# Feed-forward weights staged in another order, the last transposes in idle banks, one operand for the gate weights, and first transposes per tile

**Profile.** The page is one execution under the profiler, slowest core; times in us unless marked ns, Lnnn a source line. Parts: engine busy times, 40 slices in busy tenths (PEclk is TensorE's granted clock), DMA queues, the critical chain, the costliest instruction groups (busy, mean ns, idle before and its releaser), DMA issues.

```text
span 740.8 us, 13857 instructions
## 1 busy us (share of the span) xinstructions
PE 679.4 (92%) x4480; PEld 525.6 (71%) x4480; DVE 499.9 (67%) x1726; ACT 504.7 (68%) x1450; POOL 256.7 (35%) x390
## 2 busy tenths in 40 slices
PE   4998999989999999899868967999989999999798
PEld 3776787767777777677656745777768776777586
DVE  6667676665766676666868785767896669664522
ACT  6678877667777678787888874776687657773110
POOL 3745554424464346622553516511221112000100
PEclk9999999999999999999999997999999999999899
DMA  9653523346331563446846593444364443510101
GB/s 318 166 143 87 134 64 73 87 113 186 86 85 44 150 189 83 100 107 188 212 115 172 121 286 85 100 100 107 73 174 98 115 99 94 143 36 1 57 1 57
DMA packets 52330, 86.12 MB, mean 116 GB/s; under 512 B 8612, under 2 KB 16804, under 8 KB 52260
## 3 DMA queue, kind: packets, MB, share of 16 engines
q1 hardware_dynamic: 52256, 85.25, 44.1%
HBM read 27.55 MB, written 7.34 MB: 47 GB/s over the span
## 4 chain that ended last, share of the span: by engine, by line
PE 77%; DVE 8%; ACT 6%; POOL 4%; issue 2%; DMA 1%; SPq 1%; POOLq 0%; DVEq 0%
PE m L511 15%; PE t L472 14%; PE m L512 14%; PE m L513 14%; PE pv L505 9%; PE s L457 8%; DVE probs L657 3%; ACT probs L877 2%; PE m L472 2%; POOL probs L989 1%; DVE prob L667 1%; ACT prob L886 1%; PE m L526 1%; DVE xT_lo L741 1%; ACT xT_hi L912 1%
## 5 line engine op out<-in xcount | busy, mean ns | idle before, releaser
L657 DVE CUSTOM_DVE_ANT_0 probs<-s,mask 128x128 f32<-128x128 f32 (+3 forms) x512 | 246.6, 483 | 137.3 <-PE s L457 134.6
L877 ACT ACTIVATE probs<-probs,negmax 128x128 f32<-128x128 f32 (+3 forms) x512 | 284.4, 558 | 50.9 <-DVE negmax L657 48.2
L457 PE MATMUL s<-stack 96*128 96x128 f32 (+3 forms) x512 | 199.0, 395 | 11.1 <-DVE negmax L657 7.8
L472 PE MATMUL t<-ident,probs 128*128 128x128 f32 x1105 | 196.8, 276 | 4.3 <-POOL probs L989 2.6
L989 POOL TENSOR_SCALAR probs<-probs,rsum 128x128 f32<-128x128 f32 (+3 forms) x256 | 133.2, 539 | 190.8 <-DVE rsum L671 190.8
L886 ACT ACTIVATE prob<-t 128x384 f32<-128x384 f32 (+1 forms) x226 | 121.1, 536 | 109.3 <-PE t L472 109.3
L472 PEld LDWEIGHTS t<-ident,probs 128*128 128x128 f32 x1105 | 140.5, 141 | 50.0 <-issue 5.9
L457 PEld LDWEIGHTS s<-stack 96*128 96x128 f32 x512 | 97.8, 191 | 24.7 <-issue 8.7
L667 DVE COPY prob<-t 128x128 f32<-128x128 f32 (+1 forms) x221 | 76.6, 347 | 35.0 <-PE t L472 33.9
L877 ACT ACTIVATION_READ_ACCUMULATOR probs<-probs,negmax 128x1 f32 x512 | 98.4, 192 | 0.0
L511 PE MATMUL m<-xT_hi,w_lo 128*128 128x512 f32 x192 | 78.5, 409 | 1.5 <-DVE xT_lo L723 0.9
(11 more groups left out here) (136 smaller groups left out, 1005.3 us busy)
## 6 DMA issues: line engine op xcount, KB each, us to landing
stack<-stage SPq DMA_DIRECT2D x384, 128.0 KB, 2.3
xt<-in_x SPq DMA_DIRECT2D x16, 256.0 KB, 4.1
xres<-in_x SPq DMA_DIRECT2D x4, 1024.0 KB, 5.9
kraw<-in_ctxT SPq DMA_DIRECT2D x16, 256.0 KB, 3.3
cv<-in_ctx SPq DMA_DIRECT2D x16, 256.0 KB, 3.1
x<-xres SPq DMA_DIRECT2D x3, 1024.0 KB, 4.6
res<-x SPq DMA_DIRECT2D x8, 256.0 KB, 6.5
out<-res SPq DMA_DIRECT2D x2, 1024.0 KB, 4.8
```

What stands on the lines that cost most here:

```text
L457: nc.tensor.matmul(score_tile(P, i), stack[0:RS, P % 2, h, 0, chunk(qb)], stack[0:RS, P % 2, h, 1, 0:N], start=True, stop=True).then_inc(s ...
L472: mm = nc.tensor.transpose(dst[:, chunk(qb - kb)], probs[:, (2 * P + h) % 3, OFF[qb] + PART * kb:OFF[qb] + PART * kb + PART], ident[:, :])
L657: nc.vector.tensor_tensor_reduce(probs[:, (2 * P + h) % 3, OFF[qb]:OFF[qb + 1]], score_tile(P, i), mask[:, T - N:T], -SCALE, BIG, ALU.add, ...
L877: nc.scalar.activation(tile, tile, ACT.Exp, bias=negmax[:, P % 2, h, qb:qb + 1], scale=-1.0, accum_out=total).then_inc(p_exp, 1)
```

**Timings so far.**

- median of 3 runs: 745.69 us (744.91 to 746.27)
- profiled execution: 742.88 us, of which the span is 740.8 us
- mean granted clock of TensorE: 0.986
- busy over the span: PE 679.4 us (92%), ACT 504.7 (68%), DVE 499.9 (67%), POOL 256.7 (35%)
- chain that ended last: PE 77%, DVE 8%, ACT 6%, POOL 4%
- 440 to 460 us: PE busy 11.38 of 20 us, granted clock 0.77
- 460 to 480 us: PE busy 19.16 of 20 us, granted clock 0.98
- 480 to 500 us: PE busy 20.00 of 20 us, granted clock 1.00
- 540 to 560 us: PE busy 17.62 of 20 us, granted clock 1.00
- 620 to 640 us: PE busy 17.36 of 20 us, granted clock 1.00
- 680 to 700 us: PE busy 15.31 of 20 us, granted clock 0.91

**Computes.**

```python
# B, T, D = 4, 512, 512; 16 heads of 32; all float32
def attn(x):                      # causal, projections with biases
    q, k, v = (heads(x @ w.T + b) for w, b in ((q_w, q_b), (k_w, k_b), (v_w, v_b)))
    p = softmax(where(causal, q @ k.T * 32 ** -0.5, -inf))
    return merge(p @ v) @ o_w.T + o_b
def xattn(q, c):                  # causal, no projections
    return merge(softmax(where(causal, heads(q) @ heads(c).T / sqrt(32), -10000.0)) @ heads(c))
def ffn(x):
    top, _ = top_k(x @ W_gate.T, 2)            # W_gate is 8 x 512
    return relu(x @ W_up.T) @ W_down.T + sum(softmax(top), -1, keepdims=True) * (x @ W_expert)
x = x + attn(layernorm(x))
x = x + xattn(layernorm(x), ctx)
x = x + ffn(layernorm(x))
```

**Patch.**

- The up weights are loaded first, the expert weights second and the down weights third, all into V1; before, the order was expert, up, down, and the up weights went through `f_xln`, the buffer of the feed-forward normalization. The steps in which GpSimd splits them, and what the first normalization waits for, change with it.
- The feed-forward slots of batches 2 and 3 start four slots later. The statistics and normalizations of cross-attention batch 2 move by 4 to 10 slots, and the transposition back after the last pair stands one slot earlier.
- The four FL transposes of the last batch go to four banks that the attention no longer uses, in one slot, row tile by row tile as they are normalized.
- The high and low gate weights (8 columns each) lie side by side in one 128-column operand. Two matmuls per chunk, by the low and by the high part of x, take the place of three, and VectorE adds the two groups of columns afterwards.
- At the start TensorE runs 24 transposes of the identity, the first rstd is computed in two halves of two row tiles, the biases have a semaphore of their own, ScalarE copies the first transposed rows before it splits the WK weights, and it splits WV and WO in the first two steps.

```diff
@@ -71,9 +71,10 @@
 NS, NTB = 3, 2
...
-FEED = tuple(PAIRS * (PAIRS * (f + B + 1) + 2) + 4 for f in range(B))
+WARM = 24
...
+FEED = tuple(PAIRS * (PAIRS * (f + B + 1) + 2) + 4 + 4 * (f // 2) for f in range(B))
@@ -103,7 +104,7 @@
     if j == B + 2:
-        return [z + 14, z + 15, z + 20, z + 21]
+        return [z + 24, z + 25, z + 28, z + 29]
@@ -114,6 +115,8 @@
         return [z + 2, z + 3, z + 5, z + 6]
+    if j == B + 2:
+        return [z + 32, z + 33, z + 36, z + 37]
@@ -160,7 +163,8 @@
         for m in range(KC):
-            put(("FL", f, m), 0, u + 1 + 2 * m, 1)
+            if f < B - 1:
+                put(("FL", f, m), 0, u + 1 + 2 * m, 1)
@@ -181,6 +185,10 @@
         ended.setdefault(z + 1, []).append(key)
+    for m in range(KC):
+        key = ("FL", B - 1, m)
+        bank_of[key] = 3 + m
+        ended.setdefault(feed_start(B - 1) + 2 + m, []).append(key)
@@ -254,8 +262,8 @@
         g_raw = sb("g_raw", [PART, KC, NE])
-        g_hi = sb("g_hi", [PART, KC, PART], F32R)
-        g_lo = sb("g_lo", [PART, KC, PART], F32R)
+        g_both = sb("g_both", [PART, KC, PART], F32R)
+        g_hi, g_lo = g_both[:, :, 0:NE], g_both[:, :, NE:2 * NE]
@@ -280,7 +288,7 @@
                prob[0], xres, V[1]]
-        f_raw = {UP: f_xln, EXPERT: V[1], DOWN: V[1]}
+        f_raw = {UP: V[1], EXPERT: V[1], DOWN: V[1]}
@@ -295,7 +303,7 @@
         f_hi_done, f_lo_done = sem("f_hi_done"), sem("f_lo_done")
-        small_in, made = sem("small_in"), sem("made")
+        small_in, bias_in, made = sem("small_in"), sem("bias_in"), sem("made")
@@ -303,6 +311,7 @@
         ln_stat, ln_mv, ln_eps, ln_rstd, ln_done = (sem(n) for n in ("ln_stat", "ln_mv", "ln_eps", "ln_rstd", "ln_done"))
+        first_eps, first_rstd = sem("first_eps"), sem("first_rstd")
@@ -318,6 +327,7 @@
                                                                                 "g_step", "e2_done"))
+        gate_low = sem("gate_low")
@@ -347,7 +357,7 @@
         def out_bank(key):
-            return [*m_bank, pv_bank][BANK_OF[key]]
+            return [*m_bank, pv_bank, *s_bank, *t_bank][BANK_OF[key]]
@@ -391,7 +401,7 @@
             for i, name in enumerate(("q_b", "k_b", "v_b")):
-                sp.dma_start(bias[:, i, :], dram[name]).then_inc(small_in, 16)
+                sp.dma_start(bias[:, i, :], dram[name]).then_inc(bias_in, 16)
@@ -426,14 +436,15 @@
                     sp.wait_ge(pv_done, NT * (SELF_AT[-1] + 1))
+                    load_weight("upT", UP)
+                if s == SELF_END + 3:
+                    sp.wait_ge(f_lo_done, KC)
...
-                if s == SELF_END + 3:
...
-                    load_weight("upT", UP)
...
-                if s == SELF_END + 3:
-                    sp.wait_ge(f_lo_done, KC)
+                if s == SELF_END + 6:
+                    sp.wait_ge(f_lo_done, 2 * KC)
@@ -572,18 +583,19 @@
                         pe.wait_ge(g_lo_done, 1)
-                    mm = three(dst, (g_hi[:, c, :], g_lo[:, c, :]), (xT_hi[:, c, :], xT_lo[:, c, :]), c)
+                    nc.tensor.matmul(dst, g_both[:, c, :], xT_lo[:, c, :], start=(c == 0), stop=False)
+                    mm = nc.tensor.matmul(dst, g_both[:, c, :], xT_hi[:, c, :], start=False, stop=(c == KC - 1))
...
-                        pe.wait_ge(f_lo_done, KC + c + 1)
+                        pe.wait_ge(f_lo_done, c + 1)
...
-                        pe.wait_ge(f_lo_done, c + 1)
+                        pe.wait_ge(f_lo_done, KC + c + 1)
@@ -612,6 +624,16 @@
+            def turn_last():
+                f = B - 1
+                for t in range(NT):
+                    pe.wait_ge(f_ln, NT * f + t + 1)
+                    for m in range(KC):
+                        dst = out_bank(("FL", f, m))
+                        mm = nc.tensor.transpose(dst[:, chunk(t)], f_xln[:, t, chunk(m)], ident[:, :])
+                        if t == NT - 1:
+                            mm.then_inc(fl_mm, 1)
@@ -620,6 +642,8 @@
             pe.wait_ge(made, 5)
+            for _ in range(WARM):
+                nc.tensor.transpose(pv_bank[:, 0:PART], ident[:, :], ident[:, :])
@@ -638,12 +662,14 @@
                         turn(s, i)
+                    if z == feed_start(B - 1) + 1:
+                        turn_last()
...
-                    if s % 2 == 0 and other(s // 2 - 1) and i == 4:
+                    if s % 2 == 0 and other(s // 2 - 1) and i == (4 if s < NP else 3):
@@ -699,8 +725,10 @@
-                if t == 0:
-                    dve.wait_ge(ln_rstd, j + 1)
+                if j == 0 and t % 2 == 0:
+                    dve.wait_ge(first_rstd, t // 2 + 1)
+                if j > 0 and t == 0:
+                    dve.wait_ge(ln_rstd, j)
@@ -714,7 +742,7 @@
                     if f == 0:
-                        dve.wait_ge(f_lo_done, 2 * KC)
+                        dve.wait_ge(o_mm, NT * B)
@@ -792,8 +820,10 @@
                     dve.wait_ge(gate_t, f + 1)
-                    nc.vector.tensor_copy(logits[:, :, :],
-                                          out_bank(("FG", f))[:, :].rearrange("p (t e) -> p t e", t=NT)[:, :, 0:NE])\
+                    both = out_bank(("FG", f))[:, :].rearrange("p (t e) -> p t e", t=NT)
+                    nc.vector.tensor_copy(logits[:, :, :], both[:, :, NE:2 * NE]).then_inc(gate_low, 1)
+                    dve.wait_ge(gate_low, f + 1)
+                    nc.vector.tensor_tensor(logits[:, :, :], both[:, :, 0:NE], logits[:, :, :], ALU.add)\
@@ -825,7 +855,7 @@
             dve.wait_ge(made, 5)
-            dve.wait_ge(small_in, 64)
+            dve.wait_ge(bias_in, 48)
@@ -850,7 +880,7 @@
                         c_recip(s // 2 - 1)
-                    if s % 2 == 0 and other(s // 2 - 1) and i == 5:
+                    if s % 2 == 0 and other(s // 2 - 1) and i == (5 if s < NP else 4):
@@ -942,24 +972,25 @@
             for c in range(KC):
-                split_hi(WK, c)
-            for c in range(KC):
...
-            for i in (WV, WO):
-                for c in range(KC):
-                    split_hi(i, c)
-            act.wait_ge(small_in, 64)
+            for c in range(KC):
+                split_hi(WK, c)
+            act.wait_ge(bias_in, 48)
...
-                    act.wait_ge(g_cleared, 2)
-                    nc.scalar.activation(g_hi[:, :, 0:NE], g_raw[:, :, :], ACT.Copy).then_inc(g_hi_done, 1)
+                    act.wait_ge(g_cleared, 1)
+                    nc.scalar.activation(g_hi, g_raw[:, :, :], ACT.Copy).then_inc(g_hi_done, 1)
...
+                    for w, step in ((WV, FIRST), (WO, FIRST + 1)):
+                        if s == step and i == NT:
+                            for c in range(KC):
+                                split_hi(w, c)
@@ -988,10 +1019,17 @@
+            def first_scale(half):
+                part = slice(2 * half, 2 * half + 2)
+                pool.wait_ge(ln_mv, 2 * half + 2)
+                nc.gpsimd.tensor_scalar(veps[:, part], mv[:, part, 1], EPS, None, ALU.add).then_inc(first_eps, 1)
+                pool.wait_ge(first_eps, half + 1)
+                nc.gpsimd.tensor_tensor(rstd[:, part], veps[:, part], neg_half[:, part], ALU.pow).then_inc(first_rstd, 1)
...
-                pool.wait_ge(ln_eps, j + 1)
+                pool.wait_ge(ln_eps, j)
@@ -1051,7 +1089,8 @@
                                     pattern=[[-1, PART]], channel_multiplier=1).then_inc(made, 1)
-            ln_scale(0)
+            for half in range(2):
+                first_scale(half)
@@ -1059,7 +1098,7 @@
                     split_lo(i, c, w_lo_done[i])
-            pool.wait_ge(small_in, 64)
+            pool.wait_ge(small_in, 16)
@@ -1070,7 +1109,7 @@
                 for j in range(1, 2 * B):
-                    if s == stats_slots(j)[-1] // PAIRS + 1:
+                    if s == stats_slots(j)[-1] // PAIRS + (j != B + 2):
@@ -1083,16 +1122,14 @@
                 if s == NPS - 8:
-                    nc.gpsimd.memset(f32(g_hi[:, :, :]), 0.0).then_inc(g_cleared, 1)
-                if s == NPS - 7:
-                    nc.gpsimd.memset(f32(g_lo[:, :, :]), 0.0).then_inc(g_cleared, 1)
+                    nc.gpsimd.memset(f32(g_both[:, :, :]), 0.0).then_inc(g_cleared, 1)
...
-                    nc.gpsimd.tensor_tensor(g_lo[:, :, 0:NE], g_raw[:, :, :], f32(g_hi[:, :, 0:NE]), ALU.subtract)\
+                    nc.gpsimd.tensor_tensor(g_lo, g_raw[:, :, :], f32(g_hi), ALU.subtract)\
...
-                for n, slot in enumerate((EXPERT, UP, DOWN)):
+                for n, slot in enumerate((UP, EXPERT, DOWN)):
...
-                        if s == SELF_END + 1 + ((0, 1, 1, 1), (3, 3, 4, 4), (5, 5, 6, 6))[n][c]:
+                        if s == SELF_END + 1 + ((0, 1, 1, 1), (4, 4, 5, 5), (7, 7, 8, 8))[n][c]:
```

**Estimate beforehand.** TensorE, busy 92% of the span, was taken to bound the kernel; 2.7 + 7.5 + 2.8 + 4.3 + 1.8 = 19.1 us gave 726.6, set to 728 us as the next wait takes part; range 720 to 736.

**Outcome.** The kernel now needs 1.7% less time.

The changed kernel takes 733.3 us (median of 4 runs, 730.95 to 735.38), against 745.65 us (4 runs, 744.91 to 746.27) before: a ratio of 0.9834, 95% interval 0.9803 to 0.9865. A later measurement beside its variants gave 731.72 us (5 runs, 730.52 to 733.47) against 745.04 us: 0.9825, interval 0.9810 to 0.9840. The forecast was 728 us in a range of 720 to 736. The profiled execution took 730.95 us, with a span of 729.1 us.

What follows compares the result with a forecast made beforehand.

Steps and rivals of the forecast that it cites:

- discount: Whole kernel: part of the summed gain will be taken by the next wait, so 728 us in place of 726.6.
- the wait for the up weights: First feed-forward normalization, rstd at 443.8 us, waits until 453.3 us; staging the up weights early removes that: about 7.5 us.
- the opening: Start of the kernel: first projection matmul, at 13.99 us before, comes 2.7 us earlier by tiles, raised clock and earlier copies.
- the later feed-forward slots: Tail: one more 2.8 us projection fills the hole ahead of the transposes; four empty batch 2 slots cost about 1: 1.8 net.
- the four banks: Tail: four idle banks and eight gate matmuls put the end of the gate near 700 us, from about 704.3: 4.3 us.
- what the start of another batch leaves idle: Restaging term: the same start of the next batch left TensorE 2.4 us idle (540 to 560 us), subtracted from the gain.
- its way to the other side: SyncE's wait for the expert split, ahead of down weights and stack loads, starves scores over 10 us: 748 us; slower 0.03.
- The gate: Gate matmuls: two per chunk in place of three take away 4 per batch, 0.23 us each, over three batches: 2.8 us.
- The tail: Last batch: gate ends near 700 us, 4.3 us gained; the half-step shift of feed-forward slots gains 1.8 us net.

**Why the prediction was right or wrong.**

The measured 733.3 us (731.7 on a second occasion) lies in the range of 720 to 736, and "faster" came true. The forecast gain was 19.1 us by its terms and 17.7 after a discount; the measured one is 12.3 to 13.3, so the range held and its middle did not. Of five terms, three were oversized (the wait for the up weights, the opening, the later feed-forward slots), and two came near, one of them for other reasons than those given.

**Main cause.** The kernel got faster because TensorE lost time in which it was idle or slow, in two places. One is the stretch from 426 to 493 us, 66.4 us before and 62.2 after: TensorE no longer waits 3.1 us for loads of stacked queries and keys that came behind two weight loads, and the first feed-forward normalization no longer waits 7.7 us for the up weights. The other is the last 122 us, now 6.5 us shorter, from four gate matmuls fewer in each of two batches, the four banks for the last transposes, the later feed-forward slots, and a TensorE that doesn't fall to a lower clock ahead of the last batch. With the old staging put back, and with it the old slots of the statistics of cross-attention batch 2, the first stretch took 65.9 us, both waits were back, and every later stretch stayed within 0.1 us. So the staging is worth 3.7 us against the changed kernel's later trace. As that stretch took 61.8 to 64.4 us in the traces with the new staging that have no other edit in it, the size is 1.4 to 4.0 us; the times (734.1 us with the old staging, 733.3 and 731.7 without) don't separate it.

**The wait for the up weights: a term of 7.5 us, measured 3.7.** The wait was real and went. The prediction took the whole hole of TensorE for it, less what the start of another batch leaves idle. Three things were wrong in that. First, 3.1 us of the hole, up to 443.56 us, were a wait for the stack loads, over before the normalization was due. The new staging shortened that part as well, by 2.3 us, but not through the shared buffer: before, two weight loads of 1024 KB left within 3 us ahead of six stack loads, now one does, and the stack loads landed in 2.7 us in place of 3.9 (median). The part in which the closed wait lay became 4.2 us shorter. Second, while VectorE waited, it was only 12.1 us busy of 20 from 440 us. Without the wait it is 18.2 us busy, with the normalizations, the low parts, the softmax and the moved statistics of cross-attention batch 2 behind each other; TensorE was busy 15.5 us of the 20, where it had 17.6 at the start of batch 1 before. When four of those statistics were shortened by 2.0 us, the stretch lost 0.9 us, less than it varies by without any edit (2.6 us); that VectorE holds TensorE there is argued from its busy time and not shown. Third, the new order has GpSimd wait for these statistics (9.9 us) ahead of the last expert splits, and SyncE wait for the splits ahead of the next stack loads. These left at 468.8 us, TensorE waited 2.5 us for them, and 2.8 us of the gain were given back. With the down weights loaded one step later the stack loads left at 461.4 us, that wait was gone, and the kernel took 729.1 us. The prediction had named this wait, as its way to the other side, at over 10 us; it is real, and it costs 0.5 to 3.1 us by the traces and 2.6 by the medians. The traces differ that much because TensorE's granted clock fell in some of them for a few us (0.76 from 460 to 465 us with the later load), and a slower TensorE comes later to the load and waits less. By the Trainium skill, "DMA: Bandwidth & Descriptors", section "Anatomy of one DMA — SWDGE (gpsimd) path", a semaphore wait happens on the issuing sequencer, not in the DMA engines. The trace agrees: on SyncE the wait for one load held the six stack loads behind it, which needed nothing from the expert split.

**The opening: a term of 2.7 us, measured about 0.6.** The first projection came 1.6 us earlier in the changed kernel's first trace; over seven traces with the warming transposes it came 1.6 to 2.7 us earlier (12.39 to 11.26 us, against 13.99), so 2.7 was the best case. In the first trace the second half of the rstd was ready at 9.40 us, later than the whole one before (8.69), and the last normalization ended at 10.44 us, only 0.2 us earlier. The step that failed is that all of this carries through to the attention. The first score came only 0.4 to 2.4 us earlier, and in each of these traces it waited 1.0 to 2.1 us for its stack load, which it did not before. The first products with V began 26 us behind it in seven of the eight traces with the new opening (one of them without the warming), and 27.6 us in one whose granted clock was 0.91 from 20 to 40 us: at 49.5 to 53.0 us, 51.0 on average, against 51.7 in the one trace before. Without the warming transposes the kernel took 730.7 us, no more than with them. In the changed kernel's later trace the first projection matmuls stood 0.43 us apart again (12.50 to 12.93 us), at a granted clock of 0.50 from 12 to 15 us, the lower of the two clocks (1.2 GHz), after TensorE had been idle for 1.2 us behind the transposes. In the first trace the same idle time left them 0.23 us apart. How much of the 0.6 us is the opening's and how much its spread can't be said.

**The gate: a term of 2.8 us, measured 2.4.** One matmul fewer per chunk shows as 0.9 us in the stretch with the start of batch 1 (61.7 to 60.8 us), where the later slots play no part, and as 0.9 us in batch 2 (60.6 to 59.7 us, with the shift taken out): four times 0.23 us. In batch 0, from 426 to 493 us, it shows as at most 0.6 us (66.4 to 65.9 us with the old staging); that TensorE waits there anyway would explain it. No run took the gate's edit out alone.

**The tail: terms of 4.3 and 1.8 us, together 6.1, measured 5.6** (the 6.5 us less the 0.9 us of batch 2's gate). The end of the gate came 4.2 us nearer to the last products with V (21.2 us against 25.35). But the prediction gave this to the four banks, and they are worth 1.3 us: with the last transposes back in two banks it took 22.5 us. Of the other 2.9 us, 2.1 are the gate's, 2.27 us in place of 4.36. It has eight matmuls in place of twelve, and they stand 0.24 to 0.34 us apart, where six of the twelve stood 0.43 us apart at a granted clock of 0.72:
```profile
695.41 1.07 PE L526 MATMUL m<-ident,f_xln 128*128 128x128 f32 x8 [3.15 <-DVE f_xln L718]
```
This is the kernel before, where TensorE was idle for 3.15 us ahead of the last transposes. The changed kernel doesn't wait there, and with the shift taken out it has 1.69 us; in both the granted clock stayed at 1.00. That the longer idle time is what lowered the clock fits these rows, but no run varied it alone. The later slots are worth 0.7 us (1.4 won ahead of the last products, 0.7 lost behind them), where 1.8 were forecast. That the sum is right by half a microsecond is luck: the shares were not.

**What to carry to other kernels.**

A hole in the bottleneck engine can hold several waits: read what ended each idle time in it before pricing the closing of one. Here 3.1 us of the hole ended at a load, and the closed wait of 7.7 us made its own part 4.2 us shorter. Then look at what stands behind the closed wait: VectorE went from 12 to 18 us busy in 20, and a load that came late behind a new wait took 2.8 us back. A load that must wait for something belongs behind the loads that don't, when one engine issues them in order; that one line was worth 2.6 us more by the medians. And where an opening ends at a DMA and varies by itself by 3.5 us, compare stretches between marks of the traces, not medians alone, and compare one stretch over several traces before putting a size on an edit.

**What the runs showed of the hardware that was not expected.**

- A short idle time can cost twice. With the same wait of 2.5 us for the stack loads, the granted clock stayed at 1.00 in one trace and fell to 0.76 (475 to 480 us) in another, and from one group of products with V to the next around it it took 24.6 and 26.2 us. After an idle time of 1.81 us around 458 us it stayed at 1.00 in one trace and fell to 0.66 (460 to 465 us) in another, for 1.6 us more. What decides between the two stays open.
- With one weight load of 1024 KB ahead of six stack loads in place of two, the stack loads around them landed in 2.7 us in place of 3.9 (median), and TensorE's wait of 3.1 us for them fell to 0.9 us or less.
- The time to the first products with V varied over 3.5 us between traces (49.5 to 53.0 us), while stretches of 60 us between later marks repeated to 0.1 us. No run isolates the reason. In each warmed kernel the first score waited for a stack load, 1.0 to 2.1 us.
- The 24 transposes of the identity took 4.2 to 5.4 us in different traces, all from 2.27 us on, and TensorE ran 11 of them in the us from 5 to 6 in the trace with 4.2 us and 7 in the one with 5.4 us, so the clock rose earlier in some. The granted clock reads 1.00 there in all traces, also where the unwarmed kernel's matmuls stood 0.43 us apart; the distances are what tells. Behind them the real transposes stood 0.11 us apart in place of 0.21, yet waited 0.5 us for the second half of the normalizations: the last one started at 10.88 us, 0.45 us ahead of the kernel without warming (11.33 us).
